# Mixture-of-experts loops taken two tiles at a time, with the 64 left-over features of both tiles in one run of row tiles

**Trace summary.** How to read it: one execution, slowest core, us unless ns; L and a number is a source line. 1 busy time by engine, 2 the same in 40 slices (tenths; PEclk the granted TensorE clock), 3 DMA queues, 4 the chain that set the end, 5 groups by cost and what they waited for, 6 DMA issues and landing times.

```text
span 785.1 us, 15496 instructions
## 1 busy us (share of the span) xinstructions
PE 541.0 (69%) x5824; PEld 487.6 (62%) x5825; DVE 387.9 (49%) x1163; ACT 134.1 (17%) x300; POOL 154.1 (20%) x154
## 2 busy tenths in 40 slices
PE   5999978950033363091999953858159999999980
PEld 4999974740033341091999853647049999999970
DVE  2699858348968257925222229672822222222215
ACT  4000012223240020110334311100012112211210
POOL 1990000000000000002243310000023344444420
PEclk9999998965555555555999995975559999999995
DMA  9940000000002100012766780020055556656616
GB/s 334 389 128 1 1 0 1 1 4 0 0 3 79 68 1 0 20 62 70 192 184 175 228 306 15 1 81 0 0 154 179 166 166 179 175 162 186 168 34 240
DMA packets 35022, 81.57 MB, mean 104 GB/s; under 512 B 6647, under 2 KB 17748, under 8 KB 33812
## 3 DMA queue, kind: packets, MB, share of 16 engines
q1 hardware_dynamic: 29396, 69.36, 27.8%
q0 software_dynamic: 5568, 11.41, 5.1%
HBM read 70.33 MB, written 10.42 MB: 103 GB/s over the span
## 4 chain that ended last, share of the span: by engine, by line
PE 62%; DVE 24%; issue 5%; DMA 5%; ACT 2%; SPq 1%; POOL 0%; DVEq 0%; ACTq 0%; POOLq 0%
PE ps L811 15%; PE ps L590 11%; PE ps L791 10%; PE ps L795 6%; DMA xT<-rows,from_i 2%; PE ps L748 2%; PE ps L747 2%; DVE stat L914 2%; PE ps L683 1%; DVE xn L930 1%; PE ps L696 1%; PE ps L656 1%; DVE h L1431 1%; PE ps L657 1%; PE ps L565 1%
## 5 line engine op out<-in xcount | busy, mean ns | idle before, releaser
L388 POOL DMA_INDIRECT xT<-rows,from_i x58 | 56.3, 971 | 433.6 <-DVE to_i L1342 416.0
L811 PE MATMUL ps<-arena,xn 128*128 x696 | 128.1, 334 | 0.6 <-ACT xn L521 0.6
L811 PEld LDWEIGHTS ps<-arena,xn 128*128 128x128 f32 x696 | 111.5, 190 | 7.5 <-issue 0.8
L590 PE MATMUL ps<-arena 128*128 128x192 f32 (+1 forms) x672 | 99.2, 334 | 9.6 <-DMA arena<-x_strips 9.1
L590 PEld LDWEIGHTS ps<-arena 128*128 128x128 f32 (+1 forms) x672 | 97.5, 195 | 10.3 <-ACT arena L418 8.8
L791 PE MATMUL ps<-xT,arena 128*128 128x128 f32 x696 | 89.8, 280 | 0.0
L400 POOL DMA_INDIRECT made<-xT,to_i x58 | 57.2, 987 | 157.1 <-DVE xT L1365 101.5
L791 PEld LDWEIGHTS ps<-xT,arena 128*128 128x128 f32 x696 | 85.1, 197 | 0.1
L1365 DVE COPY xT<-ps 128x192 f32<-128x192 f32 x39 | 13.9, 358 | 134.2 <-PE ps L811 134.2
L696 PE MATMUL ps<-arena 32*32 32x16 f32 x1536 | 21.3, 211 | 66.7 <-DVE arena L1168 45.1
L696 PEld LDWEIGHTS ps<-arena 32*32 32x32 f32 x1536 | 20.0, 147 | 68.0 <-DVE arena L1168 45.3
(11 more groups left out here) (332 smaller groups left out, 783.1 us busy)
## 6 DMA issues: line engine op xcount, KB each, us to landing
arena<-ffn_a SPq DMA_DIRECT2D x58, 384.0 KB
arena<-ffn_b SPq DMA_DIRECT2D x116, 96.0 KB
arena<-x_blocks SPq DMA_DIRECT2D x16, 384.0 KB, 6.9
arena<-x_strips SPq DMA_DIRECT2D x3, 1536.0 KB, 12.3
arena<-ffn SPq DMA_DIRECT2D x4, 1152.0 KB
rows<-xn SPq DMA_DIRECT2D x8, 384.0 KB, 2.3
xn<-made SPq DMA_DIRECT2D x8, 384.0 KB, 4.1
arena<-tok_w SPq DMA_DIRECT2D x8, 288.0 KB, 7.4
```

Of the source, the lines that this page charges most:

```text
L388: pool.indirect_dma_start(sx[:, k % 4], None, F["src"], bass.IndirectOffsetOnAxis(from_i[:, k:k + 1], 0)).then_inc(sem(f"sx_in{n}{k % 4}") ...
L590: mm = pe.matmul(tok_ps(t), xs[rows, strip % GRID, 2 * j + b, 128 * c:128 * c + 128], wg[rows, w_chunk(P, b) + c, :], start=bank not in op ...
L811: mm = pe.matmul(ps[:, 6 + u, 0:DIM], hT[:, u, 128 * c:128 * c + 128], F["w2"][:, bass.ds(e2 + DIM * c, DIM)], start=(c == 0), stop=(c == ...
```

**Timings so far.**

- device time, median of 3: 790.17 us
- profiled execution: 786.91 us, span 785.1 us
- TensorE matmul busy: 541.0 us (69%)
- TensorE weight load busy: 487.6 us (62%)
- VectorE, ScalarE, GpSimd busy: 387.9, 134.1, 154.1 us
- mean granted clock: 0.793
- chain that ended last: TensorE 62%, VectorE 24%, issue 5%, DMA 5%
- loop of layer 0: about 372 to 460 us of the span
- loop of layer 1: about 578 to 763 us of the span

**Computes.**

```python
DIM, HID = 192, 768                       # 2048 tokens x 192
# layer 0: E = 4 experts, one chosen for each token
y = gelu_exact(x @ w1[e] + b1[e]) @ w2[e] + b2[e]
# layer 1: E = 8 experts, two chosen for each token
y = gelu_tanh(x @ w_fc[e]) @ w_proj[e]    # weighted by the gate and summed over both
h = h + y
```

**Patch.** The loops go by pairs of tiles. A step issues turn(k+4), up(k+2), turn(k+5), down(k), up(k+3), down(k+1), where `up` now holds only the full-height products, and after them `rest` of both tiles: the 64-row pairs of tile k+2 and then those of tile k+3. The outputs of `up` have three sets of two PSUM banks (1 to 6) where they had two, the output of `down` has one bank (7) where it had two, and the transposes keep theirs (0). Gathered rows, transposed rows and first weights have six buffers, and results have three where they had four. The transposed rows move to the buffer of the normalised rows, and so VectorE waits until those have been written to DRAM. ScalarE waits for both halves of a tile's hidden units and signals once for each tile. Both loops have an odd number of tiles: the last tile's down is issued alone behind the last step. GpSimd gathers ten tiles ahead.

```diff
-        b2_all = view(f0_at + E0 * HCH * DIM, [E0 * DIM])
-        up_at = f0_at + E0 * HCH * DIM + E0 * DIM
-        w_up = view(up_at, [4, UPW])
-        assert up_at + 4 * UPW <= 33024
+        b2_all = low.rearrange("p a b -> p (a b)")[:, 0:E0 * DIM]
+        up_at = f0_at + E0 * HCH * DIM
+        w_up = view(up_at, [6, UPW])
+        assert up_at + 6 * UPW <= 33024
...
-        sT = xT0[:, 0:512].rearrange("p (a b) -> p a b", a=2)
-        sx = xT0[:, 512:512 + 4 * DIM].rearrange("p (a b) -> p a b", a=4)
-        yo = xT0[:, 1280:1280 + 4 * DIM].rearrange("p (a b) -> p a b", a=4)
+        sT = xnf[:, 0:1536].rearrange("p (a b) -> p a b", a=6)
+        sx = xT0[:, 0:6 * DIM].rearrange("p (a b) -> p a b", a=6)
+        yo = xT0[:, 6 * DIM:9 * DIM].rearrange("p (a b) -> p a b", a=3)
...
-        def steps_of(eng, tiles, step):
-            turns = (tiles - 8) // 4
-            for k in range(4):
+        def pairs_of(eng, tiles, step):
+            rounds = (tiles - 11) // 6
+            for k in (0, 2, 4):
                 step(k, k, 0)
-            with eng.Fori(1, 1 + turns) as j:
-                for u in range(4):
-                    step(4 * j + u, u, j)
-            for k in range(4 + 4 * turns, tiles):
-                step(k, k % 4, k // 4)
+            with eng.Fori(1, 1 + rounds) as j:
+                for u in (0, 2, 4):
+                    step(6 * j + u, u, j)
+            for k in range(6 + 6 * rounds, tiles - 1, 2):
+                step(k, k % 6, k // 6)
+        def in_first(n, u, buffers):
+            return (TILES0 + buffers - 1 - u) // buffers if n else 0
+        def up_bank(u, half):
+            return 1 + 2 * (u % 3) + half
...
+                    u = k % 6
+                    if k >= 6:
+                        sp.wait_ge(sem(f"a_ps{n}"), 2 * (k - 5))
                     e = sp.value_load(te_i[0:1, 0, k:k + 1], min_val=0, max_val=HID * (F["E"] - 1))
-                    sp.dma_start(w_up[:, k % 4, 0:HID], F["w1a"][:, bass.ds(e, HID)]).then_inc(sem(f"up_in{n}{k % 4}"), 16)
+                    sp.dma_start(w_up[:, u, 0:HID], F["w1a"][:, bass.ds(e, HID)]).then_inc(sem(f"up_in{u}"), 16)
...
-                for k in range(4):
+                for k in range(10):
+                    if k >= 6:
+                        pool.wait_ge(sem(f"x_ps{n}"), k - 5)
                     load(k)
-                pool.wait_ge(sem(f"x_ps{n}"), 1)
-                load(4)
                 for k in range(N):
                     pool.wait_ge(sem(f"y_out{n}"), k + 1)
-                    pool.indirect_dma_start(F["made"], bass.IndirectOffsetOnAxis(to_i[:, k:k + 1], 0), yo[:, k % 4],
-                                            None).then_inc(sem(f"y_st{n}{k % 4}"), 16)
-                    if k + 5 < N:
-                        pool.wait_ge(sem(f"x_ps{n}"), k + 2)
-                        load(k + 5)
+                    pool.indirect_dma_start(F["made"], bass.IndirectOffsetOnAxis(to_i[:, k:k + 1], 0), yo[:, k % 3],
+                                            None).then_inc(sem(f"y_st{n}{k % 3}"), 16)
+                    if k + 10 < N:
+                        pool.wait_ge(sem(f"x_ps{n}"), k + 5)
+                        load(k + 10)
...
-                def step(k, u4, fourth_k):
-                    u = u4 % 2
+                def tile(k, u):
                     at_least(act, sem(f"b_ps{n}"), k - 1)
                     if n == 0:
                         e = act.value_load(te_i[0:1, 3, bass.ds(k, 1)], min_val=0, max_val=(E0 - 1) * HCH)
+                    act.wait_ge(sem(f"a_ps{n}"), 2 * k + 2)
                     for half in range(2):
-                        act.wait_ge(sem(f"a_ps{n}"), 2 * k + half + 1)
                         if n == 0:
                             for c in range(3 * half, 3 * half + 3):
-                                ins = act.activation(hT[:, u, 128 * c:128 * c + 128], ps[:, 1 + 2 * u + half, 128 * (c % 3):128 * (c % 3) + 128],
+                                ins = act.activation(hT[:, u % 2, 128 * c:128 * c + 128], ps[:, up_bank(u, half), 128 * (c % 3):128 * (c % 3) + 128],
                                                      ACT.Gelu, bias=b1_all[:, bass.ds(e + c, 1)])
                         else:
-                            ins = act.activation(hT[:, u, 384 * half:384 * half + 384], ps[:, 1 + 2 * u + half, 0:384],
+                            ins = act.activation(hT[:, u % 2, 384 * half:384 * half + 384], ps[:, up_bank(u, half), 0:384],
                                                  ACT.Gelu_apprx_tanh)
-                        ins.then_inc(sem(f"g_out{n}"), 1)
+                    ins.then_inc(sem(f"g_out{n}"), 1)
+                def step(k, u, j):
+                    for b in range(2):
+                        tile(k + b, u + b)
                 act.wait_ge(sem(f"rows_out{n}"), 64)
                 act.wait_ge(sem(f"tiles_ready{n}"), 1)
-                steps_of(act, N, step)
+                pairs_of(act, N, step)
+                tile(N - 1, (N - 1) % 6)
...
-                def turn(k, u, fourth_k):
-                    pe.wait_ge(sem(f"sx_in{n}{u}"), 16 * fourth_k + 16)
+                def turn(k, u, j):
+                    pe.wait_ge(sem(f"sx_in{u}"), 16 * (j + in_first(n, u, 6)) + 16)
                     at_least(pe, sem(f"x_out{n}"), k)
                     pe.transpose(ps[:, 0, 0:128], sx[:, u, 0:128], ident)
                     pe.transpose(ps[0:K1, 0, 128:256], sx[:, u, 128:DIM], ident).then_inc(sem(f"x_ps{n}"), 1)
-                def up(k, u4, fourth_k):
-                    u = u4 % 2
-                    pe.wait_ge(sem(f"up_in{n}{u4}"), 48 * fourth_k + 48)
+                def up(k, u, j):
+                    pe.wait_ge(sem(f"up_in{u}"), 48 * (j + in_first(n, u, 6)) + 48)
                     pe.wait_ge(sem(f"x_out{n}"), k + 1)
-                    at_least(pe, sem(f"g_out{n}"), 2 * k - 2)
-                    w = w_up[:, u4]
-                    def o(c):
-                        return ps[:, 1 + 2 * u + c // 3, 128 * (c % 3):128 * (c % 3) + 128]
+                    at_least(pe, sem(f"g_out{n}"), k - 2)
                     for c in range(HCH):
-                        pe.matmul(o(c), w[:, 128 * c:128 * c + 128], sT[:, u, 0:128], start=(c % 3 == 0), stop=False,
-                                  skip_group_check=True)
+                        pe.matmul(ps[:, up_bank(u, c // 3), 128 * (c % 3):128 * (c % 3) + 128], w_up[:, u, 128 * c:128 * c + 128],
+                                  sT[:, u, 0:128], start=(c % 3 == 0), stop=False, skip_group_check=True)
+                def rest(u):
                     for c in range(3):
-                        cols = slice(HID + 128 * c, HID + 128 * c + 128)
-                        m0 = pe.matmul(o(c), w[0:64, cols], sT[0:64, u, 128:256], start=False, stop=True, skip_group_check=True)
-                        m1 = pe.matmul(o(3 + c), w[64:128, cols], sT[64:128, u, 128:256], start=False, stop=True, skip_group_check=True)
+                        cols = slice(128 * c, 128 * c + 128)
+                        w = w_up[:, u, HID + 128 * c:HID + 128 * c + 128]
+                        m0 = pe.matmul(ps[:, up_bank(u, 0), cols], w[0:64], sT[0:64, u, 128:256], start=False, stop=True,
+                                       skip_group_check=True)
+                        m1 = pe.matmul(ps[:, up_bank(u, 1), cols], w[64:128], sT[64:128, u, 128:256], start=False, stop=True,
+                                       skip_group_check=True)
                     m0.then_inc(sem(f"a_ps{n}"), 1)
                     m1.then_inc(sem(f"a_ps{n}"), 1)
-                def step(k, u4, fourth_k):
-                    fixed = isinstance(k, int)
-                    u = u4 % 2
+                def down(k, u):
                     e2 = pe.value_load(te_i[0:1, 1, bass.ds(k, 1)], min_val=0, max_val=(F["E"] - 1) * HCH * DIM)
-                    if not fixed or k + 2 < N:
-                        turn(k + 2, (u4 + 2) % 4, fourth_k + u4 // 2)
-                    if not fixed or k + 1 < N:
-                        up(k + 1, (u4 + 1) % 4, fourth_k + (u4 + 1) // 4)
-                    pe.wait_ge(sem(f"g_out{n}"), 2 * k + 2)
-                    at_least(pe, sem(f"y_out{n}"), k - 1)
+                    pe.wait_ge(sem(f"g_out{n}"), k + 1)
+                    at_least(pe, sem(f"y_out{n}"), k)
                     for c in range(HCH):
-                        mm = pe.matmul(ps[:, 6 + u, 0:DIM], hT[:, u, 128 * c:128 * c + 128], F["w2"][:, bass.ds(e2 + DIM * c, DIM)],
+                        mm = pe.matmul(ps[:, 7, 0:DIM], hT[:, u % 2, 128 * c:128 * c + 128], F["w2"][:, bass.ds(e2 + DIM * c, DIM)],
                                        start=(c == 0), stop=(c == HCH - 1))
                     mm.then_inc(sem(f"b_ps{n}"), 1)
+                def step(k, u, j):
+                    def there(x):
+                        return not isinstance(k, int) or k + x < N
+                    def turn_of(x):
+                        if there(x):
```

(81 more changed lines are left out.)

**Forecast.** The prediction took TensorE to bound both expert loops. Grouping the 64-row products was to save 11 us and uncovered GELU at the loop ends to add 3 us, net 8 us less: 782 us, 8 times in 10 between 777 and 788 us.

**Outcome.** New time over old: 1.0074, so slower.

Timed side by side, the changed kernel takes 794.84 us (median of 8 runs, 790.78 to 797.54) and the kernel before 788.26 us (8 runs, 787.1 to 792.62). The ratio is 1.0074, with a 95% interval from 1.0044 to 1.0103, or about 6 us more.

What follows compares the result with a forecast made beforehand.

Steps and rivals of the forecast that it cites:

- What a tile takes of TensorE is what it costs: Both expert loops: TensorE is the bound, busy in all 40.00 us between 600 and 640 us at full clock.
- GELU, the copies and the banks: Inside a step: about 2.5 us suffices for GELU, VectorE's three copies (under 1 us) fit under up; single-bank waits only a risk.
- The turn to row tiles and back costs 0.4 us, and 28 turns fewer save 11 us: Both loops: entering and leaving 64-row products costs about 0.4 us per group; 58 groups become 30, 11 us less.
- 3 us for the uncovered GELU at the end of both loops: Odd last tile of each loop: nothing covers its GELU, 1.1 us in layer 1 and 2.1 in layer 0, 3 us more.
- The strongest way to the other side: Single banks of transposes and down cost 0.5 us a pair, six start weight loads delay gathers: 795 us; slower 0.07.

**Why the prediction was wrong.**

**The outcome and its cause.** Forecast were 782 us, 8 us under 790.17, with a range from 777 to 788 us and a chance of 0.80 for faster. The time is 794.84 us against 788.26 us beside it, a ratio of 1.0074 (1.0044 to 1.0103). The main cause is the place of a register load on TensorE, which costs about 14 us by the traces. The change grouped the 64-row products of two tiles, so that TensorE turns from full-height (128-row) to 64-row products and back once for two tiles. It also moved the load of the second weights' address from the start of a step to right ahead of the down (the product with the second weights), where in the first down of each pair it follows two transposes that wait for VectorE's last copy. In the trace of the changed kernel the copy ends at 642.68 us, the sequencer goes on at 642.7, the load starts at 642.9 and the down at 643.78, 0.6 us after the transposes are through. Without any load or address arithmetic, all else as changed, the kernel takes 780.18 us (ratio 0.9891, 0.9848 to 0.9933). With the second transposes moved behind the first down and the loads left where the change put them, it takes 781.97 us (0.9921, 0.9894 to 0.9947). With both loads behind the second down and ahead of the 64-row products, it takes 781.9 us (0.9907, 0.9872 to 0.9943).

**"What a tile takes of TensorE is what it costs."** This is the step that failed. It counted what the array does, and took it for granted that instructions come in time. The forecast checked GELU, the copies and the banks, and inside a step each was in time. It had no term for the sequencer, which executes a register load itself and hands nothing over meanwhile: with both loads at the start of a step, the transposes behind them, which need no register, started only at 648.92 us, after the second load's check at 648.6. The copies did end under the full-height products, as forecast (at 642.68 us, with products until 642.95), but the sequencer had to wait for them, and 0.3 us is less than the load and its arithmetic take. The missing term is the difference between 9.35 us a pair, the mean of 17 steps in layer 1, and 8.71 us without the gap, 11 us; six steps of layer 0 add 0.6 us each. Together that is 14 us.

The Trainium skill, Advanced Engine Details and Errata, section Sequencer Loop, says that a control instruction is executed in the sequencer's own microcode, while engine instructions are pushed into a queue. The trace agrees in that the register load has rows of its own in the sequencer, 0.30 us each, starts 0.2 us after the wait is over, and that the array is out of work when address arithmetic and check are done. The section also says that other engine instructions can be read and queued while the microcode executes; the transposes that came only after the loads, at 648.92 us, do not bear that out, and the measurement decides.

**The turn to row tiles and back costs 0.4 us, and 28 turns fewer save 11 us.** Right. With the gap gone, a pair of tiles takes 8.71 us where it took 9.15 us before and 9.10 us with the 64-row products put back behind their own full-height ones. The measured price of one turn and back is so 0.39 to 0.44 us, and 28 of them are 11 to 12 us. The Trainium skill, TensorEngine Tiling (Array Packing), section Key Properties, states that changing the tiling mode drains TensorE; the traces agree with that, with a 0.1 us hole at each change and a first record that is 0.1 us longer.

**3 us for the uncovered GELU at the end of both loops.** Right for GELU, but the ends cost 6.1 us. TensorE waits for GELU 1.14 us in layer 1 and 1.96 us in layer 0, together 3.1 us where 1.1 and 2.1 were forecast. Two things had no term. Two downs in a row share one bank, and so wait for VectorE's copy of the result, 0.64 us in layer 1 and 0.74 us in layer 0. And in layer 0 the last down, behind the 1.96 us without work, takes 3.83 us instead of 2.21, at a mean granted clock of 0.61 between 466 and 470 us. That slower down does not follow from the wait alone: in the kernel without loads it took 2.22 us behind a wait of 1.88 us.

**The sum with all terms.** 28 turns saved, 11.5 us; the late loads, +14.4 us; the ends, +6.1 us. The traced execution of the kernel before had also one wait of 1.5 us for a gather near the end of layer 0 that the changed one has not. That makes 7.5 us more. The two traces show 8.5 us more in the loops, and the timed runs about 6 us. The kernels without the gap land at 780 to 782 us, close to the forecast, partly by luck: the ends cost 3 us more than the forecast had, and the gather's wait that went had no term either.

**The strongest way to the other side**, 795 us from 0.5 us of standing still in each pair and some microseconds of late gathers, named the right time for the wrong reason (single banks, weight loads ahead of the gathers). With the same banks and no register load the standing still is gone, so the banks cost nothing inside a step. The gathers are not late either: the first transposes follow the first gather by 4.0 us in layer 0 and 4.5 in layer 1, against 4.0 and 4.6 before.

**What stays open.** The transposes of two tiles in different banks, which would take away the wait for the copies itself, were not tried: all eight banks are in use. Having them in the two halves of the one bank was not measured either. That early loads alone gave nothing (795.12 us, ratio 1.0069) is explained in kind by the trace, which shows them starting 0.6 us before the 64-row products end and running 1.3 us. But by the pairs it should have lost 4 us less than the change (9.24 against 9.35 us on the mean in layer 1, 9.04 against 9.35 in layer 0), which the medians do not show. How far ahead the sequencer can be, some 24 records by these traces, is an estimate and was not measured by itself.

**What to carry to other kernels.**

When instructions of a saturated engine are put in a new order, the register loads and address arithmetic of its sequencer are to be placed as well: behind long work already handed over, never behind a short instruction that waits late. A gap ahead of an instruction whose releaser is "issue", with all semaphores long there, asks for the sequencer's own rows. And a saving that the trace proves for each turn holds only for the order in which the engine stays fed; the change as made lost 6 us, and with two calls exchanged (the second transposes behind the first down) the same change gained 6 us.

**What the runs showed of the hardware that was not expected.**

- A register load on TensorE's side costs its sequencer about 0.5 us (0.30 us load, 0.15 us arithmetic, 0.02 us check). Two of them cost the kernel nothing that shows behind a down (781.9 us, against 780.18 us without any), and behind 64-row products 0.2 to 1.0 us a pair, 0.5 on the mean of layer 1 (795.12 us).
- The sequencer's lead looked like a number of records rather than a time; some 24 is an estimate from two places. A pair of 64-row products goes through in 0.11 us, the time of one full-height record, and a register load behind such pairs started 0.6 us before they were over, where one behind a down of 192 columns started over 2 us before its end.
- Two microseconds without work at the end of the loop of layer 0 (1.96 us) were followed by a down of 3.83 us at a granted clock of 0.61 on the mean (0.50, the level of 1.2 GHz, from 465.8 to 469 us); 1.14 us at the end of layer 1 were followed by one of 2.21 us, and 1.88 us at the end of layer 0 in the kernel without loads by one of 2.22 us.
